# Causal attention with a mixture-of-experts layer on one core: the first head pair's last row-sum step placed inside the second query rotation, and GpSimd's output-weight split placed behind the next unit's mask

## The diff under test

Two pieces of work change places. For the first pair, `diagonal_sums(n, p, 2)` is issued between the two last operations of `query_parts(1)`, the copy to the rounded part (line 1221) and the subtraction that gives the low part (line 1223); before, it followed both. It happens for 15 of the 16 n, since the last one rotates no queries. And GpSimd splits the output weights after the mask of unit 17 (v = 7 of the second pair) instead of after the sum of unit 16. This happens once in each of the 8 groups.

```diff
-                        if u == PU + 6 and b == 0:
+                        if u == PU + 7 and b == 0:
                             if not isinstance(g, int) or g >= 1:
                                 wait_apart(pool, y_done, 4 * g, pool_passed)
                             wait_apart(pool, o_in, 16 * (g + 1), pool_passed)
                             split(WOr, WOh, WOl, wo_ready)
...
-            def query_parts(c, stage_waits=()):
+            def query_parts(c, stage_waits=(), between=None):
...
-                own.add(dve.tensor_copy(ST[:, 0:2, halves[c]], SD))
-                own.wait()
+                staged = own.add(dve.tensor_copy(ST[:, 0:2, halves[c]], SD))
+                if between is not None:
+                    diagonal_sums(*between)
+                own.wait(staged)
                 dve.tensor_tensor(ST[:, 2:4, halves[c]], SD, ST[:, 0:2, halves[c]].bitcast(F32), ALU.subtract
                                   ).then_inc(rope_done, 1)
...
                         if more and p == 0:
-                            query_parts(1)
-                        diagonal_sums(n, p, 2)
+                            query_parts(1, between=(n, p, 2))
+                        else:
+                            diagonal_sums(n, p, 2)
```

## The computation

```python
def attention(x, Wq, Wk, Wv, Wo, bo):          # x: 2 x 1024 x 256, 32 heads of 64, 8 key groups
    q, k, v = split_heads(x @ Wq), split_heads(x @ Wk), split_heads(x @ Wv)
    q, k = rope(q), rope(k)
    k, v = repeat(k, 4), repeat(v, 4)
    s = (q @ k.T - slope[h] * abs(i - j)) / 8
    s = where(causal, 30 * tanh(s / 30), -inf)
    return (softmax(s) @ v).merge_heads() @ Wo + bo

def moe(x):                                    # 8 experts of 176, the two best by token, one shared of 704
    shared = silu(x @ sg.T) * (x @ su.T) @ sd.T
    out = sum(combine[:, e:e+1] * (silu(x @ gate[e].T) * (x @ up[e].T) @ down[e].T) for e in range(8))
    return out + sigmoid(x @ shared_gate.T) * shared

x = x + layernorm(attention(layernorm(x)))
x = x + layernorm(moe(layernorm(x)))
```

## Where the time went without the edit

| What | Value |
|---|---|
| Time, median of 3 runs | 1295.99 us (1293.15 to 1298.53) |
| The profiled execution's own time | 1296.39 us |
| Its span | 1294.6 us, mean granted TensorE clock 0.977 |
| TensorE matmul busy | 1208.4 us (93%) |
| VectorE busy | 851.3 us (66%) |
| ScalarE busy | 761.4 us (59%) |
| GpSimd busy | 606.6 us (47%) |
| Chain that ended last | TensorE 67%, issue 10%, VectorE 9%, GpSimd 6%, ScalarE 4% |

### Its profile

How to read it: one execution, slowest core, us unless ns; L and a number is a source line. 1 busy time by engine, 2 the same in 40 slices (tenths; PEclk the granted TensorE clock), 3 DMA queues, 4 the chain that set the end, 5 groups by cost and what they waited for, 6 DMA issues and landing times.

```text
span 1294.6 us, 20873 instructions
## 1 busy us (share of the span) xinstructions
PE 1208.4 (93%) x6448; PEld 841.8 (65%) x6448; DVE 851.3 (66%) x1347; ACT 761.4 (59%) x976; POOL 606.6 (47%) x646
## 2 busy tenths in 40 slices
PE   5988999999999999999999999999578999999996
PEld 4755665666656566666656656666356778888886
DVE  7647568577585675767757667575879555454554
ACT  4466476676666757667666666676725434242433
POOL 2366555675756756666476675667413410000000
PEclk9998899999999999999999999999788899999998
DMA  5694342523524235233262332524012200000000
GB/s 158 231 296 99 82 98 62 120 50 90 121 45 110 59 80 130 57 90 67 71 138 49 90 86 52 130 50 115 1 58 73 74 13 17 1 11 6 0 16 16
DMA packets 56520, 100.68 MB, mean 78 GB/s; under 512 B 25450, under 2 KB 31978, under 8 KB 56074
## 3 DMA queue, kind: packets, MB, share of 16 engines
q1 hardware_dynamic: 56475, 100.14, 30.5%
HBM read 34.89 MB, written 14.81 MB: 38 GB/s over the span
## 4 chain that ended last, share of the span: by engine, by line
PE 67%; issue 10%; DVE 9%; POOL 6%; ACT 4%; DMA 1%; SPq 1%; POOLq 0%; DVEq 0%; ACTq 0%
PE PS L459 28%; PE PS L596 13%; PE PS L574 7%; PE PS L575 7%; PE PS L730 7%; PE PS L612 4%; POOL sumf L1054 3%; ACT PR L905 2%; POOL sum L1054 2%; POOL PR L1045 1%; DVE stats L1143 1%; DVE ST L1221 1%; PE PS L717 1%; DVE sumf L1304 1%; DVE yacc L1332 1%
## 5 line engine op out<-in xcount | busy, mean ns | idle before, releaser
L885 ACT ACTIVATE PR<-PS 128x1024 f32<-128x1024 f32 (+1 forms) x320 | 300.4, 939 | 272.4 <-PE PS L575 267.1
L905 ACT ACTIVATE PR<-PR 128x1024 f32<-128x1024 f32 (+1 forms) x320 | 312.7, 977 | 0.0
L596 PE MATMUL PS<-PR,VS 128*64 128x512 f32 (+3 forms) x1536 | 284.7, 497 | 12.5 <-POOL PR L1045 12.5
L574 PE MATMUL PS<-QSa,KKa 128*128 128x512 f32 (+3 forms) x768 | 269.9, 362 | 6.0 <-ACT PR L885 4.7
L575 PE MATMUL PS<-QSb,KKb 68*128 68x512 f32 (+3 forms) x768 | 256.7, 350 | 0.0
L1045 POOL TENSOR_SCALAR_AFFINE_SELECT PR<-PR 128x256 f32<-128x256 f32 x256 | 131.3, 529 | 212.4 <-ACT PR L905 212.4
L596 PEld LDWEIGHTS PS<-PR,VS 128*64 128x64 f32 x1536 | 99.9, 138 | 162.6 <-issue 129.3
L574 PEld LDWEIGHTS PS<-QSa,KKa 128*128 128x128 f32 x768 | 147.7, 192 | 84.6 <-ACT PR L885 36.7
L459 PE MATMUL PS<-XTh,WF 128*128 (+1 forms) x528 | 181.2, 404 | 1.8 <-DVE yacc L1490 1.8
L1054 POOL TENSOR_TENSOR sumf<-sumf,PR 128x512 f32<-128x512 f32 x128 | 160.9, 1286 | 10.5 <-ACT PR L905 10.5
L575 PEld LDWEIGHTS PS<-QSb,KKb 68*128 68x128 f32 x768 | 147.9, 193 | 14.3
(11 more groups left out here) (146 smaller groups left out, 2091.5 us busy)
## 6 DMA issues: line engine op xcount, KB each, us to landing
QSa<-ST SPq DMA_DIRECT2D x256, 128.0 KB, 2.4
QSb<-ST SPq DMA_DIRECT2D x128, 128.0 KB, 2.5
KKa<-ks_scratch SPq DMA_DIRECT2D x64, 128.0 KB
WFr<-in_wf SPq DMA_DIRECT2D x17, 384.0 KB, 3.0
ks_scratch<-ST SPq DMA_DIRECT2D x6, 1024.0 KB, 4.4
v_scratch<-V SPq DMA_DIRECT2D x2, 2048.0 KB, 8.1
KKb<-ks_scratch SPq DMA_DIRECT2D x32, 128.0 KB
VS<-v_scratch SPq DMA_DIRECT2D x16, 256.0 KB, 3.2
```

The source lines that it names most:

```text
L574: pe.matmul(dst, KKa[b][:, keys], QSa[:, 2 * p + hh, q], start=True, stop=False)
L596: mm = pe.matmul(CTX[s0 // CH][DH * hh:DH * (hh + 1), s0 % CH:s0 % CH + w], VS[b][:, t, :], PR[:, u % NP, col:col + w], start=v in CHUNK_S ...
L885: act.activation(PR[:, u % NP, 0:w], SC[:, u % 2, 0:w], ACT.Tanh, scale=1.0 / (CAP * DH ** 0.5)).then_inc(tanh_done, 1)
L905: act.activation(PR[:, u % NP, 0:w], PR[:, u % NP, 0:w], ACT.Exp, scale=CAP).then_inc(exp_done, 1)
```

## On the chip

The kernel now needs 1.8% less time.

The changed kernel takes 1272.88 us (median of 6 runs, 1271.73 to 1275.35), against 1296.09 us for the kernel before in the same series (1293.15 to 1298.55). The ratio is 0.982, with a 95% interval of 0.9803 to 0.9837, so 21 to 26 us less. The profiled execution took 1273.54 us.

What follows compares the result with a forecast made beforehand. The prediction took TensorE to bound the attention part. Its terms, 11.7 + 10 = about 21.5 us, less a little for possible new waits, gave 1275.5 us, between 1269 and 1288 us.

Steps and rivals of the forecast that it cites:

- TensorE is the bound, so its waits count in full: Attention part: TensorE is busy nearly all the time, so a stall of it there costs its full length.
- The sum ahead of the subtraction saves 11.7 us: First pair's end: the early diagonal sum removes 15 TensorE waits of 0.78 us each, 11.7 us; a 5.4 us outlier stays.
- The later end of the subtraction: Query rotation on VectorE: the subtraction ends 0.7 us later, harmlessly, as its queries are first read some 18 us later.
- The mask first saves 9 to 11 us: Unit 17, each group: GpSimd's mask before the output-weight split is ready before TensorE asks; 9 to 11 us of 12.5.
- the mask of unit 18 still comes in time: After the moved split: GpSimd's two-part mask ends at about 561.1, while TensorE wants it at about 561.7.
- The sum of the two: Whole run: 11.7 us for the diagonal sums plus 10 us for the masks, about 21.5 us off TensorE.
- the way to the other side: Strongest rival: split delays unit 18's and later masks 2 us, TensorE stalls, clock drops; about 1299 us, no separate chance.
- waits not foreseen: Attention: a little taken off the gain, as TensorE running ahead may meet a few waits for masks or exponentials.

## Review

### Why the prediction was right, and where a step of it was off

**The main cause.** TensorE works through attention in a fixed order and is busy nearly all the time, and in each of the six middle key groups it stood still at three places: twice 0.90 us for VectorE's last diagonal sum (once in each batch), and once 1.41 us for GpSimd's mask of unit 17 (a unit is one of the 20 blocks of scores of a batch, counted from 0), which stood behind the split of the output weights. The change took all three away and brought one new wait of 0.58 us, at the next unit. The first group had a mask wait of 3.63 us, of which 1.88 us stayed, and the last one of 0.47 us. A group went from 106.4 to 103.7 us, TensorE's waits of the two kinds from 29.6 to 11.3 us over the run, and the kernel from 1296.1 to 1272.9 us. Each move made alone gave a part: with the sum alone the kernel took 1288.9 us and with the split alone 1284.8 us, against 1297.2 us for the kernel before in the same call.

**TensorE is the bound, so its waits count in full.** Near enough for the whole change. It failed as a rule for one wait taken away alone. With only the row sums moved to a later place on TensorE all fifteen waits for the sum went, and the time stayed at 1297.6 us (ratio 1.0011, 0.9996 to 1.0027): TensorE met the mask of unit 17 sooner and stood 2.22 us there and not 1.41. That left 0.9 us a group in the trace, about 6 us, and the time did not keep it; the mean clock of these runs was lower, 0.969 to 0.976 against 0.973 to 0.982, which is the likeliest taker and not shown to be it. In the pass over batch 0, GpSimd was the second bound, close behind. With the split also out of the way the same edit gave 1278.6 us, against 1294.9 us for the kernel before.

**The sum ahead of the subtraction saves 11.7 us.** In the whole change that is what the waits show (17.1 to 5.4 us, the 5.4 us wait being outside the changed places, as forecast), and each place gave 0.97 us, a little more than the idle time of 0.90 us. Standing alone the move gave 8.3 us (5.6 to 11.2): the wait at unit 17 grew to 1.85 us, 2.9 us over the run, and the mean clock was 0.972 to 0.979. The later end of the subtraction cost nothing that the trace shows. The forecast had the rotated queries first read some 18 us later; in fact their transfers were issued 0.1 us behind the subtraction, before the change and after it (at 541.46 and 530.60), but TensorE waited for them only once in either trace, 1.3 us before and 1.4 us after.

**The mask first saves 9 to 11 us, and the mask of unit 18 still comes in time.** The size was right for the waits taken away (10.6 us by the traces: about 1.4 us in each of six groups, 1.75 us in the first, 0.47 us in the last), and the second half was the step that failed. It cost 4.1 us, so that the net gain of waits was 6.6 us. It reckoned the subtraction of the split at its old 1.27 us and gave the mask of unit 18 a slack of 0.6 us; the subtraction took 2.13 us and TensorE waited 0.58 us in each of seven groups. The earlier mask had released VectorE's sum of 1024 columns, which then ran beside GpSimd's subtraction. With that sum cut to one column the subtraction took 1.28 us and the wait was gone, though the split still stood behind the mask. The Trainium skill's page "SBUF — State Buffer", section "Who interferes with whom", says that a VectorE instruction with two SBUF inputs contends with a GpSimd instruction that reads SBUF, and that the lock of the shared port pair is exclusive. The trace agrees: VectorE's sum began at 546.63 during GpSimd's copy and took 1.51 us and not its usual 1.23, and GpSimd's subtraction, begun at 547.14 during that sum, took 0.85 us longer than without it, while the two overlapped by 1.00 us.

**The sum of the two and the way to the other side.** The two terms make 21.7 us, which the forecast rounded to about 21.5 and lowered by 1 us for waits not foreseen. Its strongest rival, a stall at the mask of unit 18 and a lower clock in the denser stretch, came true in its first half, at 0.58 us and not the 1.4 us of before; the clock did not fall.

**What made up for it.** The prediction had the clock only as a risk. In the profiled executions it was a gain: before, TensorE stood 3.6 us at unit 17 of group 0, and from 130 to 142 us its mean granted clock was 0.72; after, it stood 1.9 us there, and the clock of the same stretch was 1.00. At 12 us with 0.28 of the clock missing that is about 3.4 us, by estimate. With VectorE's sum cut to one column, where the same stretch had 0.72 too, the first group took 106.16 us and the next 103.07, which makes it 3.1 us. Add the 18.3 us of waits, and fifteen times 0.07 us for the restart behind each wait for the sum, and it comes to about 22.5 us of the 22.8 us by which the span is shorter. The other executions point the same way: the mean clock was 0.981 to 0.986 in the six of the changed kernel, and 0.973 to 0.982 in thirteen of the kernel before. The forecast of 1275.5 us was thus near partly by luck, because a wait that it had not seen (4.1 us) and a clock that it had not counted (about 3 us) nearly cancelled. The Trainium skill's page "TensorE: Matmul & The Clock Gate", section "Part 1: The HAM clock gate", says that the gate sets the clock by how busy TensorE was lately. The lower clock behind waits fits this.

**What stays open.** Whether a given wait of about 2 us brings the clock down is not settled: of the waits of 1.83 to 1.86 us with the sum moved alone, that at 450 us was followed by a mean clock of 0.57 and that at 558 us by 1.00. In group 0 the length of the wait does not decide it either: behind 1.9 us there the clock from 130 to 142 us was 1.00 in the changed kernel, and 0.72 both with VectorE's sum cut to one column and with the row sums moved later and the split behind the mask. So it is not shown that the shorter wait kept the clock up, and the 3 us are those of two executions and no fixed part of the gain.

### What to carry to other kernels

A wait of the bounding engine is worth its length only up to the next engine that is nearly as late. Before pricing it, follow the stream of every other engine from that wait to the next place where they meet: here GpSimd had a weight split too many between the mask of unit 11 and that of unit 17, and with the split left in its old place, curing TensorE's wait for the sum gave 8 us when VectorE's sum was moved and none when TensorE's row sums were; both moves together gave 23 us. And when work is moved, ask what the earlier result sets free, and beside what it will then run: an operation's old duration holds only for its old neighbours.

### What the runs showed of the hardware

- GpSimd's subtraction of 128x512 from two SBUF inputs took 1.26 to 1.29 us alone and 2.13 us beside VectorE's addition of two SBUF inputs, which took 1.51 us there and 1.23 us in the median. The mask of unit 11, two selects on GpSimd, took 1.28 us beside VectorE's sum of 512 columns, which has two SBUF inputs, and 0.77 us beside VectorE's subtraction of 1024 columns with one input in PSUM.
- A wait of TensorE of 0.90 us costs 0.97 us between the starts of the matmuls around it.
- TensorE's granted clock fell to its lower level, 1.2 of 2.4 GHz, behind some waits of 1.8 to 2.2 us (0.57 behind 1.83 us, 0.50 behind 2.22 us) and stayed at full behind others (1.00 behind 1.86 us and behind 2.22 us). Where it fell at 450 us a group took 108.1 us and not 105.0 with the sum moved alone, and 109.9 us and not 105.5 with the row sums moved.
